# Second pass of the ternary weight preparation: six of every eight attention slots instead of every slot

## The edit

The second pass starts at slot 88 instead of slot 83. In every phase of eight slots the middle six have a block each, the first and the last have none. The 64 blocks thus lie in slots 89 to 172 instead of 83 to 146: in groups 3 to 7 instead of 3 to 6. The work of a block, its buffers, its waits and the order of the blocks stay. The load stream, built from the same function, follows.

```diff
@@ def tern_at(slot):
     k = slot - 16
     if 0 <= k < 2 * NU:
         return "t1", 1 + k // NU, k % NU
-    k -= 2 * NU + 3
-    if 0 <= k < 2 * NU:
+
+    p, m = divmod(slot - T2_SLOT, 8)
+    k = 6 * p + m - 1
+    if p >= 0 and 1 <= m <= 6 and k < 2 * NU:
         return "t2", 1 + k // NU, k % NU
     return None
 
 
+T2_SLOT = 24 + 2 * NU
 FIN_SLOT = 16 + 2 * NU
```

## What the kernel has to compute

```python
def attn(x):                                # W_in, W_B, W_D, W_out: 1024x1024, state of 16
    xp = x @ W_in + b_in
    Bx = (xp @ W_B + b_B) @ B_mat
    ig, fg = sigmoid(xp @ W_ig + b_ig), sigmoid(xp @ W_fg + b_fg)
    # hs: h = fg_t * h + ig_t * bx_t along the sequence
    y = tanh(hs @ C_mat + (xp @ W_D + b_D))
    y = y @ W_out + b_out + xp
    return layernorm(y) * gamma + beta

def weight_quant(w):                        # ternary weights
    scale = 1.0 / clip(mean(abs(w)), 1e-5)
    return clip(round(w * scale), -1, 1) / scale

def ffn(x):                                 # w1: 4096x1024, w2: 1024x4096
    h = act_quant(x) @ weight_quant(w1).T
    h = silu(depthwise_conv1d(h))           # three taps along the sequence
    return act_quant(h) @ weight_quant(w2).T

x = layernorm(x + attn(x))                  # x: 4 x 4096 x 1024, f32
x = layernorm(x + ffn(x))
```

## Baseline

| what | value |
| --- | --- |
| time, median of 3 | 1398.47 us (1397.37 to 1445.97) |
| profiled execution, its own time | 1399.79 us |
| its span, slowest core (core 2) | 1398.2 us (cores: 1383.1 to 1398.2) |
| PE busy | 1127.3 us (81%) |
| DVE busy | 865.0 us (62%) |
| ACT busy | 732.5 us (52%) |
| POOL (GpSimd) busy | 233.1 us (17%) |
| clip of t2 on DVE (`tk`, L850) | 64 times, first start 374.9 us, last 615.3 us |
| cast of t2 on POOL (`tb`, L1338) | 64 times, 72.5 us busy, 143.5 us idle before it |

### One profiled run, no edit

How to read it: one execution, slowest core, us unless ns; L and a number is a source line. 1 busy time by engine, 2 the same in 40 slices (tenths; PEclk the granted TensorE clock), 3 DMA queues, 4 the chain that set the end, 5 groups by cost and what they waited for, 6 DMA issues and landing times.

```text
span 1398.2 us, 25866 instructions; the slowest of 8 cores (1383.1 to 1398.2 us)
## 1 busy us (share of the span) xinstructions
PE 1127.3 (81%) x8427; PEld 844.1 (60%) x8427; DVE 865.0 (62%) x1548; ACT 732.5 (52%) x1171; POOL 233.1 (17%) x397
## 2 busy tenths in 40 slices
PE   1887799999986796899992055679797979797887
PEld 0446588888875685788882044446464656565533
DVE  3215636363645654665545368989898989898941
ACT  2116647575643544533221155767676767676742
POOL 3005001111234434432112100000000000000011
PEclk9989799999997897999996588889898999998989
DMA  7447667777575766831011273010202020201012
GB/s 212 143 165 241 205 220 224 248 239 242 185 239 161 232 215 177 268 111 61 29 49 42 74 208 96 2 28 16 63 26 68 20 73 16 73 16 46 17 60 76
DMA packets 88127, 170.80 MB, mean 122 GB/s; under 512 B 33581, under 2 KB 51681, under 8 KB 87994
## 3 DMA queue, kind: packets, MB, share of 16 engines
q1 hardware_dynamic: 78738, 146.06, 34.3%
q10 hardware_dynamic: 9256, 23.09, 4.5%
HBM read 133.17 MB, written 29.65 MB: 116 GB/s over the span
## 4 chain that ended last, share of the span: by engine, by line
PE 42%; DVE 18%; issue 17%; ACT 13%; DMA 4%; POOL 2%; ACTq 2%; DVEq 1%; SPq 1%; POOLq 0%
PE ps_a L559 10%; PE ps_a L560 10%; PE ps_a L561 10%; PE ps_o L606 5%; ACT sc_a L1217 4%; DVE sc_a L917 3%; DVE sc_a L925 3%; DVE hpre L1009 3%; ACT hq_b L1241 2%; ACT hact L1228 2%; DVE rmax L939 2%; ACT stream L1171 1%; PE ps_tr L490 1%; PE ps_tr L468 1%; PE ps_m L625 1%
## 5 line engine op out<-in xcount | busy, mean ns | idle before, releaser
L625 PE MATMUL ps_m<-r1qg,w1q 128*128 128x258 bf16 x2048 | 255.9, 280 | 52.7 <-DVE hpre L1009 38.7
L625 PEld LDWEIGHTS ps_m<-r1qg,w1q 128*128 128x128 fp8e4 x2048 | 202.3, 100 | 109.5 <-issue 62.0
L606 PE MATMUL ps_o<-w2q,hq_b 128*128 128x512 fp8e4 x1024 | 248.4, 393 | 0.0
L1217 ACT ACTIVATE sc_a<-hpre,s_convb,s_cw 128x256 f32<-128x256 f32 x256 | 139.1, 590 | 149.0 <-DVE hpre L1009 148.8
L559 PE MATMUL ps_a<-pB_h,WD_hi 128*128 128x256 bf16 (+1 forms) x512 | 144.1, 281 | 36.5 <-DVE pB_l L884 26.4
L559 PE MATMUL ps_a<-X_hi,Win_hi 128*128 128x256 bf16 (+1 forms) x512 | 140.6, 275 | 35.1 <-DVE Win_lo L673 27.7
L606 PEld LDWEIGHTS ps_o<-w2q,hq_b 128*128 128x128 bf16 x1024 | 103.3, 101 | 108.6 <-issue 12.3
L559 PE MATMUL ps_a<-X_hi,Wout_hi 128*128 128x256 bf16 (+1 forms) x512 | 142.9, 279 | 18.9 <-DVE X_lo L891 17.4
L560 PE MATMUL ps_a<-pB_l,WD_hi 128*128 128x256 bf16 (+1 forms) x512 | 144.7, 283 | 0.0
L561 PE MATMUL ps_a<-pB_h,WD_lo 128*128 128x256 bf16 (+1 forms) x512 | 144.1, 281 | 0.0
L560 PE MATMUL ps_a<-X_lo,Wout_hi 128*128 128x256 bf16 (+1 forms) x512 | 143.1, 279 | 0.0
(11 more groups left out here) (143 smaller groups left out, 1932.8 us busy)
## 6 DMA issues: line engine op xcount, KB each, us to landing
stream<-w1t_f SPq DMA_DIRECT2D x64, 512.0 KB, 5.8
stream<-w2t_f SPq DMA_DIRECT2D x64, 512.0 KB, 5.0
stream<-xo_fm SPq DMA_DIRECT2D x16, 520.0 KB, 4.6
stream<-xq_fm SPq DMA_DIRECT2D x16, 520.0 KB, 4.7
xtm<-x_tm ACTq DMA_DIRECT2D x16, 512.0 KB
r_hbm<-ab ACTq DMA_DIRECT2D x16, 512.0 KB
o_t<-r_hbm SPq DMA_DIRECT2D x16, 512.0 KB, 4.1
out_tm<-o_t SPq DMA_DIRECT2D x16, 512.0 KB, 2.7
```

The lines of the kernel that those rows point to most:

```text
L606: mm = pe.matmul(ps_o[:, nh * 512:(nh + 1) * 512], hq_b[g % 2][:, c * GW + si * 128:c * GW + si * 128 + 128], w2q[:, c * H + nh * 512:c * ...
L625: mm = pe.matmul(ps_m1[n % 2][:, i * 512:i * 512 + HW], w1q[:, c * DH + m * 128:c * DH + m * 128 + 128], r1qg[L % 2][:, c * RQW + 1:c * RQ ...
L1217: a.activation(sc_a[n % 2][:, i * GW:(i + 1) * GW], hpre[n % 2][:, i * HW + 1:i * HW + 1 + GW], AF.Identity, bias=s_convb[:, m:m + 1], sca ...
```

## Expected

PE should bind in the attention, but phase boundaries and four PSUM buffers make it wait for DVE and ACT. Terms of +30 and -16 us summed to +14 us, so 1412 us, range 1391 to 1429.

## Timing with the edit

Change in run time: +1.6%.

The changed kernel takes 1420.11 us (median), against 1397.92 us for the kernel before in the same runs: a ratio of 1.0162, 95% interval [1.0142, 1.0182], some 22 us slower. The instructions are the same in number on every engine; what is added are waits, and matmuls that run at a lower clock (PE was busy for 1132.4 us, before 1127.3).

What follows compares the result with a forecast made beforehand.

Steps and rivals of the forecast that it cites:

- The way to the other side: Attention: empty slots let GpSimd's casts and stores catch up, phase 0 shortens; about 1380 us; faster by over 2%: 0.06.
- a block in the first or last slot of a phase 0 costs little: Attention, phase 0: second slot's eviction waited for PE, last slot's clip follows its subtraction; emptying both saves little.
- the middle slots carry the cost: Attention, phase 0: the middle six slots carry DVE's serial chain and keep their blocks, so a phase costs about the same.
- the wait before phase 2: Attention: a 6.37 us wait from a ladder step behind a cast should come once more, in group 6: +6 us.
- The term of group 6's phase 0: Attention, group 6: six blocks in phase 0 raise it from 19.9 us towards 34.3 us, about +14 us.
- the lower clock: Attention: matmuls run at a lower clock behind waits like the one before phase 2, about +3 us.
- Group 7: Attention, group 7: four blocks in phase 0 take 19.5 us against about 10, some +7 us after catching up.
- group 3 gave back: Attention, group 3: it loses its five blocks in phase 1, about -7 us.
- the estimate, without a row to bear it, that empty slots would let casts, stores and ACT catch up: Attention: the empty slots let casts, stores and ACT catch up, about -9 us in all.

## Afterwards

### Why the prediction was right, and where its terms were off

The main cause: the change takes twelve blocks out of the first and last slots of phases, where they cost next to nothing, and puts them, with seven of group 3, into groups that had few or none. Of the 20.6 us by which the profiled spans differ, 19.7 lie in the groups: 20.6 us of group 6 and 8.9 us of group 7, less 6.7 us that group 3 and 3.1 us that groups 4 and 5 give back. A group with 18 blocks takes nearly as long as one with 24 (91.7 to 93.1 us against 92.6 to 95.3), and one without blocks of this pass 68.5; spread six to a phase, the same 64 blocks load one group more in full and another in part. What makes them dear is the order in phases 0 and 1: an engine stands waiting for another one's piece of the same slot. With DVE's clip and GpSimd's cast put one slot behind ACT's scaling, and nothing else changed, the kernel took 1370.96 us, 49 us less. Phase 2 hardly pays: group 3, with six blocks there and none elsewhere, takes 68.7 us.

- The forecast said slower by 14 us, 1412 us; measured were 1420 us, in the range given. The direction and the mechanism held. The way to the other side, that the empty slots let GpSimd catch up and the waits before phase 2 go, did not come: PE waited 6.03, 4.70 and 4.26 us there in groups 4, 5 and 6.
- That a block in the first or last slot of a phase 0 costs little was right. In the first, DVE waits 1.90 us for PE when the block is gone; in the last, the clip came behind the subtraction. A phase 0 took 33.6 to 34.0 us with six blocks and 34.3 with eight. With the two empty slots moved to the middle of phase 0 alone, the kernel took 1403.33 us.
- That the middle slots carry the cost, by the serial chain of eviction, copy, scaling, clip, ladder piece (a step of the layernorm and quantization of the group before) and subtraction, was right. With clip and cast one slot behind the scaling, and the scaling in the same slots, phase 0 fell from 34 to 23 us.
- That the wait before phase 2 comes from a ladder step behind a cast was right: with GpSimd's ladder pieces ahead of the casts PE's longest such wait fell from 6.0 to 2.9 us, and the kernel took 1398.72 us.
- The term of group 6's phase 0, +14 us, was read wrongly: the eviction at 607.80 us, taken as the start of the phase, is that of its second slot; the first is at 604.38 us. Before the change the phase took 23.3 us, not 19.9, and the term is +10.3 us. Behind it, 6 us for the wait before phase 2 and 3 us for the lower clock were forecast; phases 1 and 2 added 10.3. Of these the wait is 4.26 us and the lower clock about 2.5. The rest, some 3.5 us, had no term in the sum: blocks in phase 1 cost there too, as the sum itself had it for group 3. The group as a whole added 20.6 us, where 23 were forecast.
- Group 7 added 8.9 us (7 forecast, for phase 0, which added 6.9); group 3 gave back 6.7 (7 forecast).
- The step that failed in size was the estimate, without a row to bear it, that empty slots would let casts, stores and ACT catch up, for 9 us. Groups 4 and 5 gave 3.1 us on this core, and between 3.4 and -1.0 on the eight cores. There was nothing to catch up: the first loaded slot behind an empty one already has DVE's wait of 1.72 us for the scaling, and so has the next (600.08 and 604.73 us), while GpSimd waited 168.2 us for clips from 368 to 700 us. This term alone would have left the forecast 6 us short. Phases 1 and 2 of group 6 (1.3 us), group 7 (1.9) and the time outside the groups (2.5) add to that, and the misread phase 0 takes 3.7 off, so that it came out 8 us short. That these errors partly cancel is luck.

The Trainium skill, PSUM — Partial Sum Buffer, Engine vs sequencer instructions, says that the queues of ScalarE, VectorE and GpSimd are strict first in, first out. The traces agree: the subtraction stands behind the clip, which waits 1.72 us, and changing only where pieces stand in an engine's program gave 21 and 49 us.

The Trainium skill, Perfetto Trace Analysis, Identifying the Most-Contended Engine, advises to optimize the engine with the highest occupancy first, and to judge TensorE by its weight loads and its share of peak. The page's next section, Optimization Strategy, tells to find what blocks the gaps on that engine and to make that start sooner. The runs agree with the two taken together: PE's weight loads took 229 of the 330 us from 410 to 740 us of the changed kernel (DVE was busy for 166, GpSimd for 113), and the gap of PE before phase 2 led back to GpSimd, where an order of work gave 21 us. GpSimd's own occupancy, 17% of the span, would not have pointed there.

Left open: what the two orders, clip one slot behind the scaling and ladder pieces ahead of casts, give together; and how much of the 49 us comes from the one clip in six that then falls into the last slot of a phase, behind the subtraction.

### What to carry to other kernels

When background work is spread over the slots of a pipeline, count the pieces that stand where an engine has to wait for them. Here pieces taken out of the other slots gave almost nothing (a phase with six took 33.6 to 34.0 us, with eight 34.3), and the next phase that they went to paid nearly in full. Place the consumer of a piece one slot behind its producer before thinning out: here that gave 49 us. And read where a stage begins from its own first instruction, not from the first row at hand.

### What was unexpected of the hardware

That the clock falls behind a wait was reckoned with; that after a wait of 4.26 us it stays low for longer than the wait was not. Behind PE's wait before phase 2 of group 6, matmuls that ran for 0.27 us at starts 0.11 us apart took 0.42 us, 0.21 us apart, until 664.4 us, and the granted clock was 0.50 (1.2 of 2.4 GHz) from 659.3 to 664.4 us. Windows of the changed kernel: length, PE, PEld, DVE, ACT and POOL busy, granted clock, DMA share, GB/s.

```profile
659.30:664.40 5.10, 5.04 (x24) 3.61 (x25) 1.68 (x3) 3.41 (x3) 1.00 (x5) 0.50 0.26 107
664.80:675.00 10.20, 10.20 (x96) 9.32 (x94) 5.06 (x9) 3.24 (x3) 4.14 (x4) 1.00 0.68 202
```

24 matmuls in 5.1 us, where the stretch from 664.8 us, at 1.00, has 96 in 10.2 us (48 in 5.1 us): the 24 that are missing are some 2.5 us on top of the wait, an estimate from these two windows.
